# Top network of a recommendation tower: operand rows, second bias and last-layer columns changed

### Which function is being tuned?

```python
for W in (f0, f1, f2):                        # e, xk: (512, fields, 16)
    z = einsum('bfd,bgd->bfgd', e, xk).reshape(b, f * g, d)
    xk = einsum('bpd,pm->bmd', z, W)          # 128 maps each
    outs.append(xk)
h = concatenate([sum(concatenate(outs, 1), -1), dense_ctx], 1)   # (512, 384 + 16)
h = maximum(h @ W_top1 + b_top1, 0)           # 400 -> 512
h = maximum(h @ W_top2 + b_top2, 0)           # 512 -> 256
y = h @ W_top3                                # 256 -> 1
```

### Which lines change?

The first product's operands `dense_sb` and `wtd` had 17 rows (16 dense columns and a row of ones for the bias); now they have 128, with ones in `dense_sb` and zeros in `wtd` in the rest. The second bias was added by a product of one row on TensorE; now it lies as two columns in `bt2`, and VectorE adds it in the instruction that takes the maximum, which becomes two instructions of 128 columns each. The last product's stationary operand was one column of `wt3`; now this column is read 128 times, so that all 128 output partitions get the same row, of which partition 0 is used as before. `ones_row` and its memset are gone.

```diff
-        wtd = sb("wtd", [DENSE + 1, H1])
+        wtd = sb("wtd", [P, H1])
-        bt2 = sb("bt2", [1, H2])
+        bt2 = sb("bt2", [P, H2 // P])
-        ones_row = sb("ones_row", [1, P])
-        dense_sb = sb("dense_sb", [DENSE + 1, B])
+        dense_sb = sb("dense_sb", [P, B])
...
             def relu_h2(c):
                 dve.wait_ge(h2_done, c + 1)
-                nc.vector.tensor_scalar(h2s[:], l3_ps[:, 0:H2], 0.0, None, ALU.max).then_inc(h2_ready, 1)
+                if c == 0:
+                    dve.wait_ge(top_in, 80)
+                for m in range(H2 // P):
+                    cols = slice(m * P, (m + 1) * P)
+                    nc.vector.tensor_scalar(h2s[:, cols], l3_ps[:, cols], bt2[:, m:m + 1], 0.0, ALU.add,
+                                            ALU.max).then_inc(h2_ready, 1)
...
                 for k in range(H1 // P):
-                    nc.tensor.matmul(l3_ps[:, cols], wt2[:, k, cols], h1s[:, k * P:(k + 1) * P],
-                                     start=(k == 0), stop=False)
-                mm = nc.tensor.matmul(l3_ps[:, cols], bt2[:, cols], ones_row[:], start=False, stop=True)
+                    mm = nc.tensor.matmul(l3_ps[:, cols], wt2[:, k, cols], h1s[:, k * P:(k + 1) * P],
+                                          start=(k == 0), stop=(k == H1 // P - 1))
...
             def mlp3(c):
-                pe.wait_ge(h2_ready, c + 1)
+                pe.wait_ge(h2_ready, H2 // P * (c + 1))
                 for k in range(H2 // P):
-                    mm = nc.tensor.matmul(l3_ps[0:1, 0:P], wt3[:, k:k + 1], h2s[:, k * P:(k + 1) * P],
+                    col = wt3[:, k:k + 1]
+                    rep = bass.AP(tensor=col.tensor, offset=col.offset, ap=[list(col.ap[0]), [0, P]])
+                    mm = nc.tensor.matmul(l3_ps[:, 0:P], rep, h2s[:, k * P:(k + 1) * P],
                                           start=(k == 0), stop=(k == H2 // P - 1))
...
-    arrays["wtd"] = np.concatenate([top1[ZT * P:], np.asarray(inputs["b_top1"]).reshape(1, H1)], axis=0)
+    rest = np.zeros((P - DENSE - 1, H1), top1.dtype)
+    arrays["wtd"] = np.concatenate([top1[ZT * P:], np.asarray(inputs["b_top1"]).reshape(1, H1), rest], axis=0)
```

More of the change, by code:

```diff
@@ L303, in _ @@
             sp.dma_start(w1_raw, f1).then_inc(w1_in, 16)
-            sp.wait_ge(filled, 3)
+            sp.wait_ge(filled, 2)
             sp.dma_start(dense_sb[0:DENSE, :], dense_t).then_inc(dense_in, 16)
@@ L544, in _ @@
             act.wait_ge(looked_kept, len(small))
-            act.wait_ge(filled, 3)
+            act.wait_ge(filled, 2)
             keep_ep(0)
@@ L594, in _ @@
         def _(dve):
-            nc.vector.memset(ones_row[:], 1.0).then_inc(filled, 1)
             nc.vector.memset(dense_sb[:], 1.0).then_inc(filled, 1)
@@ L989, in _ @@
                     pe.wait_ge(top_in, 80)
-                    pe.wait_ge(filled, 3)
+                    pe.wait_ge(filled, 2)
                     pe.wait_ge(dense_in, 16)
@@ L1039 @@
     arrays["wt3"] = np.ascontiguousarray(np.asarray(inputs["W_top3"]).reshape(H2 // P, P).T)
-    arrays["bt2"] = np.ascontiguousarray(inputs["b_top2"]).reshape(1, H2)
+    arrays["bt2"] = np.ascontiguousarray(np.asarray(inputs["b_top2"]).reshape(H2 // P, P).T)
     arrays["dense_t"] = np.ascontiguousarray(np.asarray(inputs["dense_ctx"]).T)
```

### What did one profiled run look like?

The page is one execution under the profiler, slowest core; times in us unless marked ns, Lnnn a source line. Parts: engine busy times, 40 slices in busy tenths (PEclk is TensorE's granted clock), DMA queues, the critical chain, the costliest instruction groups (busy, mean ns, idle before and its releaser), DMA issues.

```text
span 698.2 us, 11270 instructions
## 1 busy us (share of the span) xinstructions
PE 648.6 (93%) x2967; PEld 515.0 (74%) x2967; DVE 562.6 (81%) x1538; ACT 483.5 (69%) x1530; POOL 538.8 (77%) x523
## 2 busy tenths in 40 slices
PE   5449999879999999999999999999999999999977
PEld 4317877667777878887777878887777888887757
DVE  5928999989889898878889898878889898877440
ACT  3506878749887767668887866668887767666750
POOL 6878999949989997978789997975577665657450
PEclk9669999979999999999999999999999999999999
DMA  8297632244212222045212322045211222000000
GB/s 275 59 216 239 193 98 64 25 120 110 65 46 82 62 78 61 4 78 162 72 46 72 73 78 60 5 71 151 86 45 65 74 76 61 0 2 0 1 2 0
DMA packets 70663, 53.70 MB, mean 77 GB/s; under 512 B 55043, under 2 KB 57204, under 8 KB 70262
## 3 DMA queue, kind: packets, MB, share of 16 engines
q1 hardware_dynamic: 58214, 50.84, 25.2%
q0 software_dynamic: 4320, 1.11, 1.7%
q10 hardware_dynamic: 8064, 1.02, 1.0%
HBM read 49.67 MB, written 3.28 MB: 76 GB/s over the span
## 4 chain that ended last, share of the span: by engine, by line
PE 73%; DVE 11%; POOL 6%; issue 4%; DMA 3%; ACT 2%; SPq 1%; DVEq 0%; POOLq 0%
PE l_ps L848 17%; PE l_ps L850 16%; PE l_ps L849 16%; DVE xd L724 6%; PE l_ps L869 5%; PE l_ps L861 4%; POOL scaled L440 3%; PE l_ps L826 2%; PE l_ps L828 2%; PE l_ps L827 2%; DVE xd L739 2%; POOL e_next L414 2%; PE l_ps L952 1%; DMA w<-in_small 1%; ACT scaled L513 1%
## 5 line engine op out<-in xcount | busy, mean ns | idle before, releaser
L513 ACT ACTIVATE scaled<-l_ps,e_bd 128x128 f32<-128x128 f32 x1280 | 347.6, 384 | 108.5 <-PE l_ps L850 105.5
L724 DVE SCALAR_TENSOR_TENSOR xd<-l_ps,e_bd,xd 128x128 f32<-128x128 f32 x1152 | 331.1, 344 | 74.9 <-PE l_ps L850 69.2
L440 POOL TENSOR_TENSOR scaled<-scaled 128x512 f32<-128x512 f32 x192 | 247.0, 1309 | 92.0 <-ACT scaled L513 91.0
L848 PE MATMUL l_ps<-w1h,x1h 128*128 128x512 f32 (+1 forms) x640 | 281.9, 441 | 14.5 <-DVE xd L724 12.9
L850 PE MATMUL l_ps<-w1h,x1l 128*128 128x512 f32 (+1 forms) x640 | 251.0, 392 | 0.0
L849 PE MATMUL l_ps<-w1l,x1h 128*128 128x512 f32 (+1 forms) x640 | 250.5, 391 | 0.0
L848 PEld LDWEIGHTS l_ps<-w1h,x1h 128*128 128x128 f32 x640 | 121.7, 190 | 54.3 <-DVE xd L724 23.3
L414 POOL DMA_INDIRECT e_next<-in_tbl,idx_all x135 | 134.1, 993 | 28.3 <-issue 15.5
L850 PEld LDWEIGHTS l_ps<-w1h,x1l 128*128 128x128 f32 x640 | 121.0, 189 | 26.2
L849 PEld LDWEIGHTS l_ps<-w1l,x1h 128*128 128x128 f32 x640 | 122.0, 191 | 21.2
L442 POOL TENSOR_TENSOR scaled<-scaled 128x512 f32<-128x512 f32 x63 | 79.9, 1291 | 14.8 <-ACT scaled L513 14.5
(11 more groups left out here) (83 smaller groups left out, 409.7 us busy)
## 6 DMA issues: line engine op xcount, KB each, us to landing
shifted<-et_dram SPq DMA_DIRECT2D x48, 468.0 KB
base<-et_dram SPq DMA_DIRECT2D x16, 234.0 KB
base<-et_dram SPq DMA_DIRECT2D x92, 40.0 KB
shifted<-et_dram SPq DMA_DIRECT2D x92, 40.0 KB
gs<-in_f SPq DMA_DIRECT2D x1, 2496.0 KB
w<-in_f SPq DMA_DIRECT2D x1, 2496.0 KB, 9.6
e_next<-in_tbl,idx_all POOLq DMA_INDIRECT x135
shifted<-et_dram SPq DMA_DIRECT2D x48, 44.0 KB
```

What stands on the lines that cost most here:

```text
L440: nc.gpsimd.tensor_tensor(s[step + 1], s[step], s[step + 1], ALU.add).then_inc(pool_added, 1)
L513: last = nc.scalar.activation(scaled[:, 2 * ja + tt, i * M:(i + 1) * M], l2_ps[:, 2 + tt, i * M:(i + 1) * M], ACT.Copy, scale=e[:, FOFF[j] ...
L724: nc.vector.scalar_tensor_tensor(out=acc, in0=y, scalar=e_col, in1=acc, op0=ALU.mult, op1=ALU.add).then_inc(fma_done, 1)
L848: nc.tensor.matmul(y, xh, w1h[:, rows], start=True, stop=False)
```

### How fast was the old version?

| | before |
|---|---|
| time, median of 3 runs | 701.43 us (701.07 to 703.35) |
| the profiled execution's own time | 700.0 us |
| its span | 698.2 us |
| PE busy | 648.6 us (93%) |
| DVE busy | 562.6 us (81%) |
| ACT busy | 483.5 us (69%) |
| POOL busy | 538.8 us (77%) |
| chain that ended last | PE 73%, DVE 11%, POOL 6%, issue 4%, DMA 3% |

### What happened to the run time?

Change in run time: -0.95%.

The changed kernel took 695.62 us (median of 4 runs, 694.9 to 696.06), the kernel before beside it 702.21 us: a ratio of 0.9905 with a 95% interval of 0.9884 to 0.9927, so 6.6 us or 1% less. The forecast was 691.3 us, with a range up to 695.0.

The account below looks back on a forecast made before the run. TensorE was taken to set the pace where the top network runs; 6.4, 4.6 and 0.9 us sum to 11.9, less 1.5 for other engines and 0.2 plus 0.1 in the tail: about 10.1, so 701.43 becomes 691.3 us, range 688.8 to 695.0.

Parts of the forecast that it names:

- Padding: First product padded to 128 rows: it and its successor fall to 0.22 us, about 0.40 us for each of 16, 6.4 us.
- Bias product: Second layer's one-row bias product gone: 0.61 us gained, eight times, less in the tail where one border is missing, 4.6 us.
- Last product: One-column last product made full: 0.53 to 0.44 us, and 0.20 us saved on the L848 behind; 0.3 us three times, 0.9 us.
- What other engines take back: In slots other than those TensorE paces, GpSimd or VectorE may take back some of the gain; 1.5 us allowed.
- VectorE's room: In the 19 us of four top-network slots VectorE has some 3.7 us free; the divided maximum would use 1.6.
- The step that failed: the tail: In the tail the bias gain lacks one border; the divided maximum exposes 0.2 us, the wider weight load perhaps 0.1 us.
- The way to the other side: Price is loading few-row operands, padding brings nothing, split maximum stalls products; ends at 702.5 us; chance of slower 0.01.

### Why was the prediction right in its mechanism and too high in its size?

**The main cause.** The change made the kernel 6.6 us faster because TensorE no longer pays at the borders between products of few rows, or of one output column, and the full ones around them. The runs show the price and where it falls; that it is a change between the full array and a part of it is the reading that fits them. A 128-row float32 product added 0.22 us to the chain; the one of 17 rows 0.41 and the full one behind it 0.42. After padding both take 0.22. The one-row bias product took 0.41 us and lifted the product behind it from 0.23 to 0.43; it is gone. That the price is at the border and not in the product was shown by issuing the 17-row product twice in a row, where the second added only 0.23 us, and by other row counts: 64 rows paid like 17, while 65 and 96 paid nothing. With the 17 rows put back alone the stretch from the first top-network group to the last second-layer tile took 4.0 us more, with the bias product put back alone 2.9 us more, of 7.4 us in all. The Trainium skill, page "TensorEngine Tiling (Array Packing)", section "Key Properties", says that a change of tiling mode drains TensorE, and its section "Available Configurations" has row tiles of 32, 64 and 128 rows. The step between 64 and 65 rows agrees with both. In the traces the border took 0.19 us on the way in and 0.20 on the way out.

**Padding: 6.4 us forecast.** In twelve slots it was 0.38 us each, close to the 0.40 forecast, but in the four of the last chunk 0.27, where a product of 320 columns stands behind: 5.6 us. Of these 1.7 us were lost again at once (below), which leaves 3.9.

**Bias product: 4.6 us forecast.** Right: 0.6 us in each of six slots, and in the tail the second product with its bias went from 3.08 to 2.07 us, so 4.6 us in all.

**Last product: 0.9 us forecast.** Its own 0.09 us and the 0.20 behind it were priced right, 0.26 us together where the maximum was one instruction. The two-part maximum takes VectorE 0.19 us more, as forecast (0.2), but was to be hidden in the slots; 0.12 to 0.14 us of it came out in each chunk, so 0.4 us were left of the three. VectorE already worked without a pause there.

**What other engines take back: 1.5 us allowed.** Nearly right in size, 1.7 us measured in the slots, but the forecast named no cause. VectorE's room was read as 3.7 us in 19, with fixed durations. One of its instructions has none: the join of two operands in SBUF took 0.68 us where it was free, 1.34 us in these slots before, and 2.97 us after, as it now began just behind the start of two additions of GpSimd, one after the other, and waited for both. TensorE then stood still for 0.6 us, and the slot became 0.5 us longer instead of 0.4 us shorter, in two of four chunks. With a form of that instruction that reads one operand it took 0.68 us beside the same additions, and both slots came out at the 4.38 us of the undisturbed ones.

**The step that failed: the tail.** The forecast let the tail (from the last second-layer tile to the end) shrink by the bias products, about 0.9 us, less 0.3 us for the divided maximum and the wider weight load, and put TensorE's clock at nothing, without a reason. The clock is the term that failed; the other terms of the tail were right. At full clock the bias products gave 1.0 us, the maximum took 0.18 us more and the last product 0.11 us more. The chain of the kernel before:

```profile
693.25 0.41 PE l_ps L904 x2
...
695.20 0.44 DVE h2s L747
695.63 0.04 issue
695.68 0.61 PE l_ps L911 x4
```

and of the changed kernel:

```profile
690.73 0.62 DVE h2s L749 x2
691.35 0.04 issue
691.39 0.72 PE l_ps L915 x4
```

With TensorE kept busy in its wait by 20 added matmuls, in both kernels alike, the tail did shrink by 0.7 us, from 26.7 to 26.0 us. Without them it grew: 27.1 and 26.8 us in two profiles of the kernel before, with 3.4 us at half clock each, against 28.9 and 27.8 us in two of the changed kernel, with 10.2 and 6.8 us. Ahead of the products on `eblk` the chain has about 5 us without TensorE there, and the granted clock falls to half between 1 us before and 2 us after the end of that wait. With it kept busy there the change was worth 8.65 us (701.25 to 692.6) in place of 6.3 to 6.6, so the clock took about 2 us of the gain, the largest part of what the forecast of 10.1 lacked. The kernel before gained only 0.55 us by the same measure, within its uncertainty. The clocks of all runs of the two kernels as they are point the same way, but to less: averaged over the whole run, the granted clock was 0.969 in the ten runs of the changed kernel (0.963 to 0.975) and 0.972 in the forty runs of the kernel before (0.966 to 0.976). That is 3.6 us more at half clock; the two tails of the changed kernel differ by 3.4 us at half clock and by 1.1 us, so it is an estimated 1.2 us. Why the changed kernel meets the longer stretch more often is open, and with runs that overlap so much a share of chance can't be ruled out.

**The sum.** 5.6 for padding, 3.6 for the bias in the slots and 0.4 for the last product, less 1.7, is 7.9 us; 7.4 to 7.6 were measured ahead of the tail, and some tenths are given back in the slots between. With 0.7 us of the tail that is about 8.2, and less 2 us for the clock about 6.2, where 6.6 and, timed again, 6.3 us were measured. Against the forecast of 10.1 the padding is 0.8 us short (0.5 of it in the last chunk), the last products with the divided maximum 0.5, the other engines took 0.2 more than allowed, the clock about 2, and those tenths are the rest.

**The way to the other side** was that the price lay in loading an operand of few rows and padding brought nothing. The changed kernel's own chain refutes it, with 0.22 us for the padded product. Its 702.5 us were not added up from any row. The 1.4 us that the changed kernel's profile lost ahead of the top network is not the change's: a second profile of the kernel before lost 1.1 us there as well, and with TensorE kept busy in the tail the changed kernel reached the first group with the top network at 201.5 us, the kernel before at 201.9.

### What carries over to other kernels?

Where a product of at most 64 rows, or of one output column, stands alone among full ones, price both its borders: about 0.4 us for few rows here, and 0.27 us where a product of 320 columns stood behind. Pad it to over 64 rows, or set such products side by side. Before trusting an engine's idle share, look at the spread of its instructions' durations: one with a minimum of 0.7 us and a maximum of 7 waits inside itself, and will wait differently when anything near it moves. For a gain of 1% look at the clock of the tail in more than one profile.

### What was not expected of the hardware?

The join of two SBUF operands on VectorE did not only wait for the GpSimd addition that was running. In the rows it waits through several additions one after the other, up to 7.13 us for 0.68 us of work, as if it were passed over between them. The kernel with the one-operand form was 18 us (2.6%) faster than the changed one, nearly three times what the change gave; it leaves GpSimd's half out of the sum, so that is the price of the wait, with all that it holds up, and not a version to use.
